# Where the causal mask of the attention's row maxima is added: TensorE in the bank, or VectorE in its maximum

### Which function is being tuned?

```python
q = _apply_rotary((x @ wq).reshape(b, s, H, HD), cos, sin)
k = _apply_rotary((x @ wk).reshape(b, s, H, HD), cos, sin)
scores = jnp.einsum('bqhd,bkhd->bhqk', q, k) * scale
scores = jnp.where(causal[None, None], scores, jnp.finfo(scores.dtype).min)
probs = jax.nn.softmax(scores, axis=-1)
out = jnp.einsum('bhqk,bkhd->bqhd', probs, v).reshape(b, s, d)
```

### What was edited?

Up to the end of the second turn, a unit that holds the diagonal gets a second matmul into the same bank, identity times the 128x128 mask, on the last 128 columns; VectorE then takes a plain row maximum of it. That holds for 112 of the 512 units with a diagonal: 32 in the opening and 3 right behind it, 45 in the first turn, 32 in the second. From there on the units are as before. The opening's first unit also waits for the constants (identity and mask in bf16).

```diff
+        MASKED_TURNS = 2
...
-                nc.tensor.matmul(bank[:, 0:w], q_rows[buf][0:ROWS, h, i * P:(i + 1) * P],
-                                 k_rows[buf][0:ROWS, h, half * D:half * D + w], start=True, stop=True).then_inc(ring_ready, 1)
+                masked = base < ring_base(MASKED_TURNS) and (i * P) // D == half
+                last = nc.tensor.matmul(bank[:, 0:w], q_rows[buf][0:ROWS, h, i * P:(i + 1) * P],
+                                        k_rows[buf][0:ROWS, h, half * D:half * D + w], start=True, stop=not masked)
+                if masked:
+                    last = nc.tensor.matmul(bank[:, w - P:w], ident_b[:], causal[:], start=False, stop=True)
+                last.then_inc(ring_ready, 1)
...
                         if n == 0:
+                            pe.wait_ge(ready, 1)
                             pe.wait_ge(lo_ready, TILES)
...
-                if (i * P) // D == half:
+                if base >= ring_base(MASKED_TURNS) and (i * P) // D == half:
                     nc.vector.tensor_tensor_reduce(out=bank[:, 0:w], in0=bank[:, 0:w], in1=behind[:, D - w:D], scale=1.0,
                                                    scalar=NEG, op0=ALU.add, op1=ALU.max,
                                                    accum_out=part_max[:, h, i, half:half + 1]).then_inc(ring_done, 1)
```

### What does the profiler show before the change?

The page is one execution under the profiler, slowest core; times in us unless marked ns, Lnnn a source line. Parts: engine busy times, 40 slices in busy tenths (PEclk is TensorE's granted clock), DMA queues, the critical chain, the costliest instruction groups (busy, mean ns, idle before and its releaser), DMA issues. The chain is left out here.

```text
span 1048.8 us, 19063 instructions
## 1 busy us (share of the span) xinstructions
PE 1016.9 (97%) x6350; PEld 635.7 (61%) x6350; DVE 763.5 (73%) x2284; ACT 564.6 (54%) x1185; POOL 280.5 (27%) x509
## 2 busy tenths in 40 slices
PE   5999999999999999899999999999999999989998
PEld 4888778887888886533434444444344444338886
DVE  4777657676766667998888889888888988313564
ACT  3545454443323332265767776776777777763332
POOL 2564795443346664540000000000000000000131
PEclk9999999999999999988999999999999999999999
DMA  9601000001003375474324444422344440000012
GB/s 269 221 2 41 41 1 1 1 2 41 1 1 91 91 134 138 101 151 62 106 39 63 62 62 62 57 44 40 49 62 63 61 62 3 2 2 0 1 70 91
DMA packets 46605, 62.61 MB, mean 60 GB/s; under 512 B 12201, under 2 KB 24873, under 8 KB 46001
## 3 DMA queue, kind: packets, MB, share of 16 engines
q1 hardware_dynamic: 44736, 60.79, 27.8%
q10 hardware_dynamic: 1776, 0.66, 0.3%
HBM read 42.16 MB, written 18.87 MB: 58 GB/s over the span
## 5 line engine op out<-in xcount | busy, mean ns | idle before, releaser
L1485 ACT ACTIVATE att_probs<-bank 128x512 f32<-128x512 f32 (+3 forms) x768 | 326.9, 497 | 129.7 <-PE bank L1366 118.9
L1625 DVE CUSTOM_DVE_ANT_0 bank<-bank,att_behind 128x128 f32<-128x128 f32 (+3 forms) x512 | 247.1, 501 | 25.6 <-PE bank L1332 24.6
L1362 PE MATMUL bank<-att_q_rows,att_k_rows 99*128 99x512 bf16 (+3 forms) x768 | 225.8, 332 | 4.6
L1332 PE MATMUL bank<-att_k_rows,att_q_rows 96*128 96x512 bf16 (+3 forms) x768 | 224.5, 334 | 4.7 <-DVE att_part_max L1625 3.3
L1629 DVE TENSOR_REDUCE att_part_max<-bank 128x1 f32<-128x512 f32 x256 | 175.9, 687 | 10.8 <-PE bank L1332 9.2
L1380 PE MATMUL bank<-att_probs,att_v_rows 128*32 128x512 f32 (+3 forms) x1536 | 160.6, 497 | 0.0
L1332 PEld LDWEIGHTS bank<-att_k_rows,att_q_rows 96*128 96x128 bf16 x768 | 65.7, 98 | 153.9 <-DVE att_part_max L1625 77.0
L1362 PEld LDWEIGHTS bank<-att_q_rows,att_k_rows 99*128 99x128 bf16 x768 | 73.7, 98 | 74.1 <-ACT att_probs L1485 44.8
L295 PE MATMUL bank<-w_hi,ffn_xt_lo 128*128 128x512 f32 x256 | 109.8, 429 | 2.1 <-DVE x L529 0.9
L1366 PE MATMUL bank<-att_ident_b,att_causal 128*128 128x128 bf16 x512 | 108.2, 221 | 0.0
L1539 POOL COPY att_v_rows<-v_then_o 128x512 f32<-128x512 f32 x16 | 9.8, 611 | 348.1 <-PE bank L1380 348.0
(11 more groups left out here) (162 smaller groups left out, 1763.5 us busy)
## 6 DMA issues: line engine op xcount, KB each, us to landing
att_q_rows<-q_parts SPq DMA_DIRECT2D x96, 128.0 KB, 4.3
att_k_rows<-k_parts SPq DMA_DIRECT2D x96, 128.0 KB, 7.1
q_parts<-att_parts SPq DMA_DIRECT2D x48, 128.0 KB, 2.4
k_parts<-att_parts SPq DMA_DIRECT2D x48, 128.0 KB, 2.4
x<-in_L_attn_data SPq DMA_DIRECT2D x4, 1024.0 KB, 12.5
out<-x SPq DMA_DIRECT2D x16, 256.0 KB, 2.0
raw<-in_L_ffn_W_base SPq DMA_DIRECT2D x1, 1024.0 KB, 7.5
raw_mask<-in_L_attn_mask SPq DMA_DIRECT2D x1, 1024.0 KB, 8.0
```

Of the source, the lines that this page charges most:

```text
L1332: nc.tensor.matmul(bank[:, 0:w], q_rows[buf][0:ROWS, h, i * P:(i + 1) * P], k_rows[buf][0:ROWS, h, half * D:half * D + w], start=True, sto ...
L1362: last = nc.tensor.matmul(bank[:, 0:z - a], k_rows[buf][0:ROWS + 3, h, j * P:(j + 1) * P], q_rows[buf][0:ROWS + 3, h, a:z], start=True, st ...
L1485: nc.scalar.activation(probs[j % 2][:, h, a:z], scores[n % NBANK][:, 0:z - a], ACT.Exp, scale=float(HD) ** -0.5).then_inc(exped, 1)
L1625: nc.vector.tensor_tensor_reduce(out=bank[:, 0:w], in0=bank[:, 0:w], in1=behind[:, D - w:D], scale=1.0, scalar=NEG, op0=ALU.add, op1=ALU.m ...
```

### How long did it take before?

| | before |
|---|---|
| time, median of three runs | 1050.6 us (1049.34 to 1050.81) |
| time of the profiled execution, and its span | 1050.71 us, 1048.8 us |
| TensorE matmul, busy | 1016.9 us, 97% |
| VectorE, busy | 763.5 us, 73% |
| ScalarE, busy | 564.6 us, 54% |
| VectorE, add mask and maximum, 512 instructions | 247.1 us, mean 501 ns |
| VectorE, accumulator read that follows each of them, 512 | 72.3 us, mean 141 ns |
| VectorE, plain row maximum of 512 columns, 256 | 175.9 us, mean 687 ns |
| TensorE, mask added in the second pass, 512 matmuls of 128 columns | 108.2 us, mean 221 ns |

### What was predicted before the run?

TensorE was taken to bound the opening and most of the first two turns, VectorE only the first turn's end. Matmuls 3.7 us less VectorE's 0.7 us gave 3.0 us more, 1053.6 us, range 1048.8 to 1056.6 us.

### What happened to the run time?

Change in run time: +0.4%.

The kernel became slower: 1054.1 us median of seven runs (1052.45 to 1056.15), against 1050.6 us before (1048.06 to 1051.5), a ratio of 1.004 with a 95% interval of 1.003 to 1.005. The medians are 3.5 us apart.

What follows compares the result with a forecast made beforehand.

Steps and rivals of the forecast that it cites:

- A mask matmul takes 0.06 us from start to start: On TensorE, each added 128-column matmul costs 0.06 us at full clock, 6.7 us for 112 units.
- The opening pays about 1.3 us of its 1.9 us: In the opening, 32 units add 1.9 us of TensorE time, of which short stalls take up about 0.6 us.
- The first turn pays 1.8 us: In the first turn, some 30 units before the tail add 1.8 us of TensorE time.
- The second turn pays 0.6 us: In the second turn, the matmuls add 1.9 us of TensorE time, part of it absorbed; 0.6 us is left.
- the 3.7 us on the path: Over the opening and first two turns, the part of the added matmuls' time expected to lengthen the kernel: 3.7 us.
- VectorE gives back 0.7 us: Plain maxima save 0.02 to 0.03 us a unit, counting where VectorE is the limit, about a quarter of units: 0.7 us.
- The way to the other side: At either turn's start, fuller TensorE work and sooner freed banks spare low clock: some 4 us back; faster-outcome chance 0.18.

Runs made afterwards that it cites:

- TensorE's part alone: From the change, VectorE adds the mask itself again while the 112 mask matmuls stay; 1056.2 us, ratio 1.0044 to the kernel before.
- its part alone: From the change, VectorE's plain maxima kept, mask matmuls removed, exponent scale a hundredth; 1049.6 us, ratio 0.9988 to the kernel before.
- the three parts: Three kernels with the change kept only in the opening (and three units behind), first turn or second turn; ratios 1.0008, 1.0005, 0.9997 to the kernel before.

### Why was the prediction right, and where it was off?

The prediction was 1053.6 us, 3.0 us slower; the change took 1054.1 us, 3.5 us slower. The main cause is the one it named: the 112 added matmuls of 128 columns run on TensorE, which had hardly any rest there. With these matmuls alone, VectorE left as it was, the kernel took 1056.2 us, a ratio of 1.0044; with VectorE's plain maxima alone, which leaves the mask out of them, 1049.6 us, a ratio of 0.9988; with each matmul made twice, 1057.8 us, 1.0064. By stages, one profiled execution of each kernel: the opening (the last four steps of the projections, up to the first exponential) went from 51.27 to 52.56 us, the first turn from 37.07 to 39.34, the second from 32.53 to 32.74. Low clock below means TensorE at 1.2 instead of 2.4 GHz; where TensorE sets the pace, half of such time is taken as lost, since a mask matmul took 0.11 us from start to start there and 0.06 us at the full clock.

- *A mask matmul takes 0.06 us from start to start.* So it did in the first turn, 464.57 to 464.63 us. The Trainium skill (TensorE: Matmul & The Clock Gate, the section "Wait — 56ns, not 53.3ns?") gives 55.6 ns for 128 columns at the full clock; the trace agrees there. In the opening the price was higher. From a unit of 512 columns to the second projection matmul behind it TensorE took 0.46 us before (418.72 to 419.18) and 0.57 us with the mask matmul (440.33 to 440.90):

```profile
418.72 0.39 PE L1332 MATMUL bank<-att_k_rows,att_q_rows 96*128 96x512 bf16 x1
418.76 0.58 PE L1321 MATMUL bank<-att_xt_lo,w_hi_q 128*128 128x512 f32 x1
419.18 0.40 PE L1322 MATMUL bank<-att_xt_hi,w_hi_q 128*128 128x512 f32 x1
```

```profile
440.33 0.39 PE L1334 MATMUL bank<-att_k_rows,att_q_rows 96*128 96x512 bf16 x1
440.56 0.22 PE L1337 MATMUL bank<-att_causal,att_ident_b 128*128 128x128 bf16 x1
440.58 0.48 PE L1323 MATMUL bank<-att_xt_hi,w_hi_k 128*128 128x512 f32 x1
440.90 0.40 PE L1321 MATMUL bank<-att_xt_hi,w_lo_k 128*128 128x512 f32 x1
```

- *The opening pays about 1.3 us of its 1.9 us, the rest going into short stalls.* The opening did grow by 1.29 us, and by 1.28 us with the change kept there alone, but not in the way forecast, so that this term came out by luck. Up to the last projection matmul TensorE's stream grew by 2.2 us (41.06 to 43.23 us from the opening's start) and used up the 0.8 us for which it had been idle before 440 us: 3.0 us for 32 mask matmuls, 0.09 us each. Some 0.9 us came back behind the projections, where TensorE waits for VectorE's negated maxima and where less low clock lay (4.9 us against 6.9); how much each of the two gave is open.
- *The first turn pays 1.8 us.* It did. Up to its last exponential the turn grew by 2.84 us (29.12 to 31.96). About 1.0 us of that is the clock, which was low for 2.1 us more there: with the change kept in the opening alone, the untouched first turn still grew by 1.09 us, for 2.0 us more of low clock. That leaves 1.8 us; with the first turn alone changed it was 1.3 us with 1.0 us less of low clock, again 1.8; with each matmul made twice, 3.47 us at the same low clock as before, 1.7 for one set. The turn's end became 0.56 us shorter (7.94 to 7.38), by VectorE's plain maxima and because 3.0 us of low clock were gone from it.
- *The second turn pays 0.6 us* (what is left of the 3.7 us on the path). This is the mis-sized term. In the change's profile the turn grew by 0.21 us, but the 3.8 us of low clock that the kernel before has in it were absent. With the second turn alone changed and the low clock as before, the matmuls cost 1.41 us; from one set of matmuls to two, with no low clock in the turn, 1.43 us. Where the low time has to be allowed for by half, they come to 1.5 us (TensorE's part alone) and 2.1 us (the change). Little was absorbed.
- So the matmuls cost about 1.3 + 1.8 + 1.4 = 4.5 us, and the forecast had 3.7.
- *VectorE gives back 0.7 us.* The size of its saving by unit was right, 0.01 to 0.04 us where a trace shows both kinds, but only some 0.2 us reached the path, at the end of the first turn: 7.68 us with its part alone against 7.94, and 7.38 in the change against 7.60 with TensorE's part alone. In the opening, where VectorE was as busy as TensorE (9.43 and 9.38 us of ten at 415 us), its part alone gave nothing, 51.32 us against 51.27.
- *The way to the other side was the clock: some 4 us back, near 1047 us.* From the forecast's own 1053.6 us, 4 us less would be 1049.6. Half of this came. The first low stretch stayed 10.2 us long and moved further into the first turn; the second was gone in the profiled execution, and behind the attention the clock was low for some 3.4 us less (110.5 us from the last reciprocal to the end against 112.3 us). That the added matmuls brought this about is not shown: with the matmuls alone the second stretch was there, 6.6 us of it inside the second turn.

The three stages grew by 3.8 us in the profiled execution and the stretch behind the attention shrank by 1.8 us, which is why that execution is only 1.8 us above the kernel before. The slowest of the seven runs, at a granted clock of 0.985, are 5.5 us above its median. So it is in part luck that the median came within 0.5 us of the forecast: the matmuls cost more than forecast, VectorE gave back less, the clock moved time both ways between the stages, and the seven runs themselves lie 3.7 us apart.

The Trainium skill (TensorE: Matmul & The Clock Gate, "Part 1: The HAM clock gate") says that the gate's monitor runs freely and is not started by the kernel, so that where the clock changes depends on where the work happens to lie. That agrees with a low stretch that begins at 444.5 us before and at 447.7 us after, when the work around it moved by 1.1 us.

What stays open: changed alone, the three parts add 0.7, 0.5 and -1.0 us to the median of the kernel before, which is not the 3.5 us of the whole. In the traces the stages add up to 3.9 us changed one by one and 3.8 us together; the rest is probably in where each run meets the low clock, but only one execution of each kernel was traced.

### What carries over to other kernels?

Read an instruction's price from the distance between two starts: the masked maximum with its read showed 0.69 and 0.14 us, and replacing it saved 0.01 to 0.04 us. Read it among the neighbours that it will have: the same mask matmul cost 0.06 us among the scores and 0.09 us between the projections. Work moved to an engine that hardly rests costs most of its time in that stretch, here about 4.5 us for 112 matmuls that take 0.06 us or more. And where differences are a few tenths of a per cent, compare stage lengths together with the low-clock time inside each stage, since a delay ahead of a turn can lengthen the turn itself.

### What did the runs show that was not expected?

- The low stretch of the clock does not move with the work: 2.9 us later for a turn 0.94 us later, so an untouched turn lost 1.09 us. Half of the low time accounted, within 0.2 us, for every turn in which nothing but that was changed (+1.09 us for 2.0 us more; +0.41 us for 0.9 us more; +0.43 us for 1.2 us more). The low time at the first turn's end, where VectorE sets the pace, is not counted in this.
- TensorE's clock fell in the kernel before at 485.4 us although the engine was at work: from 480 to 485 us it was busy for 3.76 us, waiting on VectorE between units for 0.42 us at most. In the change, with 3.89 us of five at 485 us and 4.13 us at 490 us, the clock stayed full; with TensorE's part alone, 3.84 and 4.40 us there, it fell at 491.9 us. The busy time of these stretches does not tell the two apart.
